# Another order of rows, ring slots and score chunks between a graph layer and its neighbour search

**Profiler page.** How to read it: one execution, slowest core, us unless ns; L and a number is a source line. 1 busy time by engine, 2 the same in 40 slices (tenths; PEclk the granted TensorE clock), 3 DMA queues, 4 the chain that set the end, 5 groups by cost and what they waited for, 6 DMA issues and landing times.

```text
span 2874.8 us, 24610 instructions
## 1 busy us (share of the span) xinstructions
PE 2610.7 (91%) x9716; PEld 1616.1 (56%) x9716; DVE 2234.6 (78%) x868; ACT 1043.6 (36%) x1180; POOL 819.6 (29%) x710
## 2 busy tenths in 40 slices
PE   0479898899999996778999999999999899999998
PEld 0234343344678884556777777777777644444443
DVE  5978888887678885999999999999999922453334
ACT  0000000001566664446666667676666500000000
POOL 0000000000000000003555555565556407765500
PEclk9989999999999998999999999999999999999999
DMA  9999999997889980003343433343344489999983
GB/s 398 390 401 396 415 374 377 385 378 285 316 325 359 371 326 9 1 0 110 117 125 115 134 114 120 120 125 124 116 126 122 134 326 390 352 352 333 342 330 146
DMA packets 95489, 702.74 MB, mean 244 GB/s; under 512 B 12716, under 2 KB 26076, under 8 KB 61980
## 3 DMA queue, kind: packets, MB, share of 16 engines
q1 hardware_dynamic: 85884, 680.13, 62.7%
q0 software_dynamic: 9504, 21.22, 2.3%
HBM read 692.83 MB, written 8.47 MB: 244 GB/s over the span
## 4 chain that ended last, share of the span: by engine, by line
PE 65%; ACT 2%; DMA 1%; DVE 1%; issue 1%; SPq 0%; POOL 0%; DVEq 0%
PE score_ps L1074 26%; PE prod_ps L952 17%; PE prod_ps L1102 10%; PE prod_ps L1025 6%; PE score_ps L1067 3%; ACT scores_odd L619 1%; ACT scores_even L619 1%; PE score_ps L1140 1%; PE score_ps L1131 0%; DMA late_ring<-adj_tiles 0%; DMA y_rows<-x_y 0%; PE score_ps L1016 0%; PE score_ps L1007 0%; SPq L422 0%; DVE lower_ring L738 0%
## 5 line engine op out<-in xcount | busy, mean ns | idle before, releaser
L474 POOL TENSOR_TENSOR lower_quarters<-quarters,upper_piece 128x512 fp32r<-128x512 f32 x416 | 530.2, 1297 | 416.7 <-ACT upper_piece L593 416.7
L952 PE MATMUL prod_ps<-ring,y 128*128 128x512 f32 x928 | 423.5, 614 | 54.0 <-DMA ring<-adj_tiles 53.9
L952 PE MATMUL prod_ps<-late_ring,y_late 128*128 128x512 f32 x1024 | 444.9, 595 | 3.2 <-DMA late_ring<-adj_tiles 3.2
L1074 PE MATMUL score_ps<-z_h 128*128 128x512 f32 x1024 | 347.4, 420 | 0.0
L952 PEld LDWEIGHTS prod_ps<-ring,y 128*128 128x128 f32 x928 | 180.7, 197 | 288.8 <-issue 243.1
L619 ACT COPY scores_even<-score_ps 128x1024 f32<-128x1024 f32 x256 | 260.0, 1016 | 219.7 <-PE score_ps L1074 219.7
L660 DVE TENSOR_TENSOR half_sum<-ring 128x4096 f32<-128x4096 f32 x57 | 252.2, 4425 | 112.3 <-DMA ring<-adj_tiles 112.2
L619 ACT COPY scores_odd<-score_ps 128x1024 f32<-128x1024 f32 x256 | 260.0, 1016 | 210.5 <-PE score_ps L1074 210.5
L952 PEld LDWEIGHTS prod_ps<-late_ring,y_late 128*128 128x128 f32 x1024 | 194.5, 191 | 243.6 <-issue 241.4
L1074 PE MATMUL score_ps<-z_l,z_h 128*128 128x512 f32 x1024 | 321.8, 396 | 0.0
L1074 PE MATMUL score_ps<-z_h,z_l 128*128 128x512 f32 x1024 | 316.0, 390 | 0.0
(11 more groups left out here) (110 smaller groups left out, 2867.1 us busy)
## 6 DMA issues: line engine op xcount, KB each, us to landing
ring<-adj_tiles SPq DMA_DIRECT2D x170, 2048.0 KB, 9.7
late_ring<-adj_tiles SPq DMA_DIRECT2D x76, 2048.0 KB, 9.3
quarters<-adj_tiles SPq DMA_DIRECT2D x208, 512.0 KB, 4.0
park<-adj_tiles SPq DMA_DIRECT2D x14, 2048.0 KB, 9.7
x_y<-x_part SPq DMA_DIRECT2D x12, 512.0 KB, 3.9
y<-x_part SPq DMA_DIRECT2D x1, 4096.0 KB, 19.1
work<-d_row POOLq DMA_DIRECT2D x8, 512.0 KB, 9.1
y_rows<-x_y SPq DMA_DIRECT2D x8, 512.0 KB, 5.5
```

The costliest lines, as they stand in the source:

```text
L474: nc.gpsimd.tensor_tensor(lower_quarters[:, b, at_c], quarters[:, b, at_c], upper_pieces[i % UP][:, :].bitcast(fp32), ALU.subtract).then_i ...
L952: last = nc.tensor.matmul(prod_ps[:, ds((m % 2) * SB + c * BANK, BANK)], stationary(b), moving(b * SB + c * BANK), start=start and b == 0, ...
L1074: last = nc.tensor.matmul(score_ps[:, n % 4 * BANK:(n % 4 + 1) * BANK], still[:, t * P:(t + 1) * P], moving[:, n * BANK:(n + 1) * BANK], s ...
```

**Starting point.**

| what | value |
|---|---|
| median of 3 runs | 2875.17 us (2871.31 to 2876.78) |
| profiled execution, its own time | 2876.71 us |
| its span in the profile | 2874.8 us |
| busy, share of the span: TensorE, VectorE, ScalarE, GpSimd | 91%, 78%, 36%, 29% |
| TensorE busy in 1040 to 1080 us, 1080 to 1120 us, 1180 to 1220 us | 40.0, 21.7, 30.1 of 40 us |
| VectorE busy in the same stretches | 35.5, 14.2, 39.2 of 40 us |
| TensorE busy in 1500 to 2200 us | 700 of 700 us |

**Computes.**

```python
def _lap_mul(A, x):
    d = 1.0 / jnp.sqrt(jnp.sum(A, axis=-1))
    return d[:, None] * (A @ (d[:, None] * x))
z = _lap_mul(A, x) @ W1 + b1
z = jax.nn.leaky_relu(z, negative_slope=0.1)
sq = jnp.sum(z * z, axis=-1)
d2 = sq[:, None] + sq[None, :] - 2.0 * (z @ z.T)
S = jnp.exp(-jnp.sqrt(jnp.maximum(d2, 0.0) + 1e-10) / (2.0 * sigma))
order = jnp.argsort(-S, axis=-1)
ranks = jnp.argsort(order, axis=-1)
S = jnp.where(ranks < k, S, 0.0)              # k = 4, sigma = 1
out = _lap_mul(S + A, x) @ W2 + b2
return _layernorm(x + out, axis=-1)
```

**Modification.** The rows are done in the order 7, 5, 6, 4, 3, 2, 0, 1 (before: 7, 5, 6, 4, 3, 2, 1, 0), so row 1 is the last. Halves 44 to 55, those of the last row, don't use the ring's slot 3; the small tiles of the last row's layer and of the split norms lie there. The norms of the seven other rows are turned, split, stored and loaded during the last row, those of the last row by themselves later. The last row's layer uses `prod_ps` and tiles of its own. ScalarE and VectorE split z in a new order, the first block's chunk pairs are taken in the order 2, 1, 3, 0, each after waits for its own chunks of z, and the squares of the last row come behind the first pair. In blocks 1 to 11 the column terms are issued chunk by chunk instead of pair by pair. The diff, cut to its core:

```diff
@@ -81,8 +80,10 @@
             RING_NO[n] = len(ring_tiles)
             ring_tiles.append(n)
 
+    Z_ROWS = [SUPERS - 1, SUPERS - 3, SUPERS - 2, *range(SUPERS - 4, 1, -1), 0, 1]
+
     def down(k):
-        return k and SUPERS - 1 - k if k > 2 else (SUPERS - 1, SUPERS - 3, SUPERS - 2)[k]
+        return Z_ROWS[k]
 
     def right_of(k):
         return SUPERS - 1 - down(k)
...
@@ -95,6 +96,12 @@
 
     LAYER_AT = [max(row_start(k + 1) + 1, 5 + 2 * k) for k in range(SUPERS - 1)]
     LOWER_ORDER = [SUPERS - 2, SUPERS - 1, *range(SUPERS - 3, 0, -1)]
+    LOWER_AT = {5: row_start(3), 4: row_start(4), 3: row_start(5), 2: row_start(5) + 4, 1: row_start(6)}
+    LAST = SUPERS - 1
+    LAST_Z = down(LAST)
+    UPPER_Z = [0, 2, 4, 5, 6, 3, 7, 1]
+    LOWER_Z = [0, 4, 5, 2, 3, 6, 7, 1]
+    FIRST_PAIRS = [2, 1, 3, 0]
 
     def low_done(p, h):
         return 2 * p + h + 1
...
@@ -137,6 +144,8 @@
         works = [at(f"work{i}", C + i * SB * WORD, [P, SB]) for i in range(4)]
         half_sum = at("half_sum", C, [P, HCOLS])
         lap_t, pre_z, z_sq, d_bcast = works
+        lap_last = at("lap_last", E + (HCOLS + SB) * WORD, [P, SB])
+        z_sq_last = at("z_sq_last", E + (HCOLS + 3 * SB) * WORD, [P, SB])
         d_rows = at("d_rows", C + 3 * SB * WORD, [BLOCKS, P])
         scores = [at("scores_even", A, [P, N]), at("scores_odd", B, [P, N])]
         z_h = at("z_h", C, [P, N], fp32r)
...
@@ -167,8 +176,16 @@
             at_slot = (RING_NO[n] * 2 + h) % SLOTS * HCOLS + start
             return ring[:, at_slot:at_slot + size]
 
+        raw_slots, raw_before = [], []
+        for v in range(row_start(SUPERS)):
+            slot = (2 * len(ring_tiles) - 4 + v) % SLOTS
+            if v >= row_start(LAST):
+                slot = [v_slot for v_slot in raw_slots[-SLOTS:] if v_slot != SLOTS - 1][0]
+            raw_before.append(max((u for u in range(v) if raw_slots[u] == slot), default=None))
+            raw_slots.append(slot)
+
         def raw_at(v):
-            return (2 * len(ring_tiles) - 4 + v) % SLOTS * HCOLS
+            return raw_slots[v] * HCOLS
 
         def whole_slot(v, start=0, size=HCOLS):
             return ring[:, raw_at(v) + start:raw_at(v) + start + size]
...
@@ -320,17 +340,30 @@
             for k, j in high_tiles():
                 for h in range(2):
                     v = row_start(k) + j * 2 + h
-                    free = [(s_prod_half, high_done(v - SLOTS))] if v >= SLOTS else tile_used(ring_tiles[v // 2 - 2], h)
+                    free = tile_used(ring_tiles[v // 2 - 2], h) if v < SLOTS else [(s_prod_half, high_done(raw_before[v]))]
                     load_half(TILES1 + v // 2, down(k), down(k) + 1 + j, h, whole_slot(v), free)
 
+            sq_flat = sq_rows.rearrange("r (q g b) p -> g r q (b p)", g=4, b=BANK // P)
+
+            def store_sq(first, last):
+                sp.dma_start(sq_rows[:, first * PER:last * PER, :].rearrange("r b p -> b r p"),
+                             rows_bf[first * PER:last * PER, :, :]).then_inc(s_sqst, 16)
+
+            def load_sq(g, first, last):
+                sp.dma_start(neg_half_sq[32 * g:32 * g + 3, first * BANK:last * BANK].rearrange("r (q c) -> r q c", c=BANK),
+                             sq_flat[g][:, first:last, :]).then_inc(s_sqld, 16)
+
             sp.wait_ge(s_split, 5)
-            sp.dma_start(sq_rows.rearrange("r b p -> b r p"), rows_bf[:, :, :]).then_inc(s_sqst, 16)
-            sp.wait_ge(s_sqst, 16)
-            sp.wait_ge(s_prod_half, 2 * PROD2)
-            sq_flat = sq_rows.rearrange("r (q g b) p -> g r q (b p)", g=4, b=BANK // P)
+            store_sq(0, LAST_Z)
+            store_sq(LAST_Z + 1, SUPERS)
+            sp.wait_ge(s_sqst, 32)
             for g in range(4):
-                sp.dma_start(neg_half_sq[32 * g:32 * g + 3, :].rearrange("r (q c) -> r q c", c=BANK),
-                             sq_flat[g]).then_inc(s_sqld, 16)
+                load_sq(g, g // 2, SUPERS // 2)
+            sp.wait_ge(s_split, 10)
+            store_sq(LAST_Z, LAST_Z + 1)
+            sp.wait_ge(s_sqst, 48)
+            for g in (2, 3):
+                load_sq(g, 0, 1)
 
             def load_group(g):
                 sp.dma_start(x_y2[:, :], x_in[:, ds(g * SB, SB)]).then_inc(s_xg, 16)
...
@@ -564,26 +599,29 @@
             upper_half(0)
             upper_half(1)
             keep_product(LOW - 1)
+            def upper_z(c):
+                nc.scalar.copy(z_h[:, c * SB:(c + 1) * SB], conv1_t[:, c * SB:(c + 1) * SB]).then_inc(s_zh, 1)
+
             for v in range(2, row_start(SUPERS)):
                 upper_half(v)
+                if v == LAYER_AT[LAST - 1] + 6:
+                    act.wait_ge(s_sqps, LAST)
+                    upper_z(0)
+                    upper_z(2)
                 for k in range(SUPERS - 1):
                     if v == LAYER_AT[k] + 2:
                         pre_activation(k)
                     if v == LAYER_AT[k] + 3:
                         square(k)
-            last = SUPERS - 1
-
-            def upper_z(c):
-                nc.scalar.copy(z_h[:, c * SB:(c + 1) * SB], conv1_t[:, c * SB:(c + 1) * SB]).then_inc(s_zh, 1)
-
             act.wait_ge(s_prod_half, 2 * PROD2)
-            for c in range(SPLIT_FIRST, SUPERS):
+            for c in (4, 5, 6):
                 upper_z(c)
-            pre_activation(last)
-            square(last)
-            act.wait_ge(s_sqps, SUPERS)
-            for c in range(SPLIT_FIRST):
-                upper_z(c)
+            act.wait_ge(s_lap, SUPERS)
+            upper_z(3)
+            pre_activation(LAST)
+            upper_z(7)
+            square(LAST)
+            upper_z(1)
 
             def upper_piece(w, i):
                 if i % PB == 0:
...
@@ -613,9 +651,10 @@
                 if t >= 2:
                     act.wait_ge(s_at, t - 1)
                 w, g = t - LAG, t // PER - 1
-                for q in range(PER // 2):
+                for pos in range(PER // 2):
+                    q = FIRST_PAIRS[pos] if t == 0 else pos
                     for c in (2 * q, 2 * q + 1):
-                        act.wait_ge(s_chunk, t * PER + c + 1)
+                        act.wait_ge(s_chunk, t * PER + 2 * pos + c % 2 + 1)
                         nc.scalar.copy(scores[t % 2][:, c * SB:(c + 1) * SB],
                                        score_ps[:, c % 2 * SB:(c % 2 + 1) * SB]).then_inc(s_evac, 1)
                     if w >= 0:
...
@@ -724,13 +763,31 @@
 
             def copy_sq(k):
                 dve.wait_ge(s_sqps, k + 1)
-                nc.vector.tensor_copy(sq[:, down(k) * PER:(down(k) + 1) * PER], sums_ps).then_inc(s_sq, 1)
+                nc.vector.tensor_copy(sq[:, down(k) * PER:(down(k) + 1) * PER], sums_last if k == LAST else sums_ps).then_inc(s_sq, 1)
 
             def lower_y(gg):
                 dve.wait_ge(s_y1h, gg)
                 dve.wait_ge(s_prod_half, max(low_done(PRODUCT_NO[ii, gg], 1) for ii in range(gg, SUPERS)))
                 nc.vector.tensor_tensor(y1_l[:, gg * SB:(gg + 1) * SB], y1[:, gg * SB:(gg + 1) * SB],
                                         y1_upper(gg).bitcast(fp32), ALU.subtract).then_inc(s_y1l, 1)
+
+            def split_sq(n, rows):
+                dve.wait_ge(s_sqt, n + 1)
+                if n > 0:
+                    dve.wait_ge(s_sqst, 32)
+                elif n == 0:
+                    dve.wait_ge(s_prod_half, high_done(max(u for u in range(row_start(LAST)) if raw_slots[u] == SLOTS - 1)))
+                nc.vector.tensor_scalar(rows_t[:, 1, :], rows, -0.5, None, ALU.mult).then_inc(s_split, 1)
+                dve.wait_ge(s_split, n * 5 + 1)
+                nc.vector.tensor_copy(rows_bf[:, 0, :], rows_t[:, 1, :]).then_inc(s_split, 1)
+                dve.wait_ge(s_split, n * 5 + 2)
+                nc.vector.tensor_tensor(rows_t[:, 2, :], rows_t[:, 1, :], rows_bf[:, 0, :],
+                                        ALU.subtract).then_inc(s_split, 1)
+                dve.wait_ge(s_split, n * 5 + 3)
+                nc.vector.tensor_copy(rows_bf[:, 1, :], rows_t[:, 2, :]).then_inc(s_split, 1)
+                dve.wait_ge(s_split, n * 5 + 4)
+                nc.vector.tensor_tensor(rows_bf[:, 2, :], rows_t[:, 2, :], rows_bf[:, 1, :],
+                                        ALU.subtract).then_inc(s_split, 1)
 
             def lower_half(v):
                 for q in range(2):
...
@@ -1013,9 +1061,14 @@
                 if not (isinstance(k, int) and k == 0):
                     pe.wait_ge(s_sq, k)
                 for b in range(PER):
-                    last = nc.tensor.matmul(sums_ps[:, b:b + 1], z_sq[:, b * P:(b + 1) * P], ones[:, :],
+                    last = nc.tensor.matmul((sums_last if k == LAST else sums_ps)[:, b:b + 1],
+                                            (z_sq_last if k == LAST else z_sq)[:, b * P:(b + 1) * P], ones[:, :],
                                             start=True, stop=True)
                 last.then_inc(s_sqps, 1)
+
+            def transpose_sq(rows_done, rows):
```

(94 more changed lines are left out.)

**Forecast.** TensorE was taken to bound the high rows, then a chain up to the first top search, then VectorE's two passes per block. 2875 - 16 + 30 = 2889 us, said as 2887 us for a warm clock; 8 in 10 between 2878 and 2896.

**Outcome.** About level: a run takes 0.29% more time than it did.

| what | before | after |
|---|---|---|
| median of 22 runs each, taken side by side | 2871.66 us | 2878.60 us |
| lowest to highest | 2865.11 to 2877.91 | 2873.54 to 2887.64 |
| ratio, 95% interval | | 1.0029 (1.0021 to 1.0036) |
| span of the profiled execution | 2874.8 us | 2882.8 us |

The change makes the kernel 0.29% slower: 8.3 us by the ratio, 6.9 us by the medians. The first top search comes 13.8 us sooner after the last high product, and the blocks behind it run faster, but the high products as a whole, from their first cast to the end of the last one, have become 33.6 us longer (383.9 us instead of 350.3 us).

The account below looks back on a forecast made before the run.

Parts of the forecast that it names:

- The cost: In the last row's halves, loads reusing the slot of the half just before make TensorE stand three times: 30 us.
- The stand: Before halves 46, 50 and 54, TensorE stands about 10 us each: a load of 8 us and a cast of 1.91 us.
- What fills it: During TensorE's stands in the last row, the layer and the squares of the row before fill about 5 us.
- The clock behind it: After each stand of TensorE the granted clock should fall, for some 2 us more each.
- The gain of the earlier start: Between the last high product and the first top search, which should start near 1112 instead of 1124.29: 12 us gained.
- The gain from a warm clock: At the start of the score blocks, a warm clock may gain some us; the forecast went from 2889 to 2887 us.
- The gain of the column terms: Column terms chunk by chunk should take the 0.35 us gap out of twelve blocks: 4 us.
- The sum: For the whole kernel: 2875 - 16 + 30 = 2889 us, stated as 2887 us; slower was given 0.80.
- The way to the other side: Three loads land sooner and the clock holds: stands cost 15 us in all, time 2874 us; faster was given 0.08.

**Why the prediction was right.**

**The main cause.** The kernel got slower (ratio 1.0029, interval 1.0021 to 1.0036) because the rule that keeps the last row's loads out of one ring slot gives halves 46, 50 and 54 of the high products the slot of the half just before them. Their loads can't be issued before TensorE has finished that half, so TensorE stands for 8.2, 8.4 and 9.8 us. With the three allowed slots given out in turn and all else of the change kept, the kernel took 2851.65 us, 0.69% less than the kernel before (2871.65 us). With the slot rule alone put into the kernel before, it took 2909.88 us, 37 us more. So the rule costs the changed kernel about 28 us by the timed runs and 32 us by the traces, and the rest of the change wins about 20 us.

**The cost, forecast at 30 us, was right in kind and nearly in size.** It was 30 us of stands, less 5 us of work that fills them, plus 5 us of slow clock; the trace has 30.1 less 3.7 plus 6.6, which is 33.0 us. (Three times the 2 us forecast for the clock would be 6; the sum took 5.)
- The stand: I estimated 8 us for a load with no other ahead of it and 1.9 us for a cast. The trace shows 7.8 to 8.1 us from the end of the half to the start of the cast, and 2.0 us from there to the first matmul. The Trainium skill, page "DMA: Bandwidth & Descriptors", section "Anatomy of one DMA — SWDGE (gpsimd) path", gives a fit of about 2 us plus the bytes at 436 GB/s, measured on the GpSimd path; for 2 MB that makes an estimate of 6.8 us. The trace shows 1 us more, on SyncE's queue and with the release and the issue in it; and as 2.6 to 2.7 MB moved in each of these waits, part of it is the next load, already under way beside this one.
- What fills it: I took 5 us for a layer and the squares beside the stands. They took 1.88 and 1.84 us, 3.7 us together.
- The clock behind it: I took 2 us for each stand. The halves behind the stands took 2.3, 2.2 and 2.0 us more than 5.44 us. Windows of the changed kernel, cut at the first two stands (stretch and its length in us; busy us of TensorE, its weight loads, VectorE, ScalarE and GpSimd; mean granted clock as a share of 2.4 GHz; DMA share; GB/s):

```profile
1024.00:1032.00 8.00, 0.00 (x0) 0.02 (x1) 0.10 (x1) 2.03 (x2) 0.00 (x0) 0.66 0.95 399
1032.00:1040.00 8.00, 7.99 (x25) 6.42 (x26) 7.59 (x4) 6.66 (x5) 0.00 (x0) 0.70 0.83 356
1040.00:1058.00 18.00, 17.95 (x88) 15.09 (x86) 11.34 (x7) 8.15 (x5) 0.00 (x0) 1.00 0.38 131
1058.00:1066.40 8.40, 0.02 (x1) 0.05 (x1) 0.29 (x2) 2.06 (x2) 0.00 (x0) 0.66 0.94 394
1066.40:1074.00 7.60, 7.60 (x24) 5.93 (x24) 7.20 (x4) 6.41 (x5) 0.00 (x0) 0.70 0.84 358
```

In these two stands TensorE has nothing to do and the DMA share is 0.94 to 0.95; the mean granted clock is 0.66 there and 0.70 in the half that follows, where the passes start at 1.2 GHz and end at 2.4 GHz; then it is 1.00. The 0.66 is a mean of the two levels: in steps of 1 us the granted clock is 1.00 up to 1026 us and 0.50 (1.2 GHz) from 1027 to 1036 us. The Trainium skill, page "TensorE: Matmul & The Clock Gate", section "What's actually happening", says that an idle array falls to 1.2 GHz and has to work its way back to 2.4 GHz; the trace agrees, at about 2.2 us for each stand.

**The gain of the earlier start, forecast at 12 us, was right.** With the slots in turn and the column terms as before, the kernel was 13 us faster than the kernel before (ratio 0.9956, interval 0.9941 to 0.9970). In the traces the time from the last high product to the first search fell from 40.6 us to 26.7 us in the changed kernel and 25.3 us in that run. The way there was the forecast one too: in the changed kernel TensorE starts the first pair of score chunks 6.1 us after the last high product (forecast 6.3 us, before 21.2 us), behind three splits of z on VectorE. I didn't test the order of the rows, of the splits and of the pairs one by one, so how the gain divides among them isn't shown. The gain from a warm clock, for which I had taken another 2 us off, did not come. The first passes of the first two pairs are, before and then after:

```profile
1105.47 1.22 PE L1074 MATMUL score_ps<-z_h 128*128 128x512 f32 x2
...
1111.27 0.73 PE L1074 MATMUL score_ps<-z_h 128*128 128x512 f32 x2
```

```profile
1120.41 0.73 PE L1126 MATMUL score_ps<-z_h 128*128 128x512 f32 x2
...
1126.44 1.22 PE L1126 MATMUL score_ps<-z_h 128*128 128x512 f32 x2
```

The slow passes only moved from the first pair (4.9 us before, 3.4 us after) to the second (3.3 us before, 4.7 us after).

**The gain of the column terms, forecast at 4 us, was the term that was mis-sized.** Put alone into the kernel before it won 8 us (ratio 0.9973, interval 0.9964 to 0.9983). I had counted only VectorE's gap of 0.35 us in each block. The period in fact fell by 0.42 us (17.84 to 17.42 us; in the trace the next pass even starts 0.09 us before the end of the one before it), which is 4.6 us over eleven periods, and I left out what comes behind: TensorE, no longer tied to ScalarE pair by pair, has worked ahead when the pieces of the second product begin with block 12. The first piece starts 2.3 us after the search of block 11 instead of 4.5 us, and the step from block 11 to block 12 costs 18.1 us instead of 20.3 us. These two make 6.8 us; the rest of the 8 us lies within the uncertainty of the runs.

**The sum, and the luck in it.** I said 2887 us, 12 us slower than the 2875.17 us then known, and 8 in 10 between 2878 and 2896 us. It was 7 us by the medians, 8 us by the ratio: the gains were some 4 us larger than forecast, and the kernel before came out 3.5 us lower, at 2871.66 us. Both pulled the same way, and the 2878.60 us lie only 0.6 us inside the range, which is luck; the sign and the mechanism are not. The way to the other side that I had named, with stands of only 15 us in all, did not come about: they cost 33 us with their slow clock.

**What stays open.** The traces put the slot rule at 32 us and the timed runs at 28 us, with about 5 us of uncertainty; the profiled execution of the changed kernel took 6.0 us more than its median, that with the slots in turn 2.8 us less. Alone in the kernel before, the rule cost 37 us, 9 us more than within the change. Of this the 3.7 us of layer and squares, which there fill none of the stands, are explained; the rest is about as large as the uncertainty. The lag of 9.7 us at the first piece is 8.0 us at the end. Near the end of the searches, at about 2300 us, where the rest of the second product begins, TensorE waits 11.2 to 11.6 us for a load in the three kernels with the earlier start and 9.8 us for an addition in the kernel before. I did not follow this.

**What to carry to other kernels.**

Before a buffer is taken out of a ring, write down for every transfer which earlier one it has to wait for: here a list of twelve numbers showed three loads that waited for the half just before them, and a rule of one line turned a gain of 20 us into a loss of 8 us. A ring of three in turn did nearly as well as a ring of four (352.1 us against 350.3 us for the high products). It leaves two halves of 5.44 us, 10.9 us, for a landing of 8 us and a first cast of 1.9 us; by this estimate it just suffices. And where two engines pass a pair of buffers back and forth, wait for the one buffer that the next instruction writes; it can be worth more than the visible gap, because the engine also gets ahead for the stage that follows.

**What the runs showed of the hardware that I had not expected.**

A load of 2 MB landed in 9.7 us in the median of 170 loads. In the three stands, with no load ahead of it, the cast of the new half started 7.8 to 8.1 us after its slot came free, release and issue included; I had only an estimate for this. And the waits for loads with three slots hardly showed: in the kernel with the slots in turn, ScalarE waited for loads before eleven of the twelve halves 44 to 55, 24.8 us in all, and only 0.2 us of that reached TensorE, as the casts stayed ahead of its passes.
